# The second norm of a row tile in four pieces, over six steps of the output projection

## What was changed

The norm of a tile that starts at step N is queued like this: VectorE's statistics and ScalarE's root at N, VectorE's scale and shift and ScalarE's four pieces at N + 1, VectorE's four products at N + 2, ahead of that step's eviction, GpSimd's four adds at N + 2 and N + 3, two each, ahead of that step's add of the projection, the transposes and their copies at N + 4 (N + 2 before), the gate scores at N + 5 (N + 3 before). `y1` has four buffers in place of two; two of them lie where small constants and rows lay, so the load of `iota` moves to another place and to a later point of SyncE's queue. The steps N change, and a wait on `h2_p` is added ahead of the gate's sigmoid.

```diff
-NORM_STEP = {78: 0, 80: 1, 82: 2, 84: 3, 86: 4, 89: 5, 92: 6, 96: 7}
-LAST = 100
+NORM_STEP = {77: 0, 80: 1, 83: 2, 85: 3, 87: 4, 90: 5, 93: 6, 96: 7}
+LAST = 102
...
-        y1 = turn
+        y1 = [turn[0], turn[1], rowsA[:].bitcast(F32), modr[:]]
...
-        iota = rowsA[:, 0:256].bitcast(F32)
+        iota = small[:, 128:384].bitcast(F32)
...
-            s.wait_ge(u_mm, 48)
-            s.dma_start(iota, dram["iota"]).then_inc(iota_ld, 16)
             for t in range(4):
...
+            s.wait_ge(p_mm, 48)
+            s.dma_start(iota, dram["iota"]).then_inc(iota_ld, 16)
             s.wait_ge(mod_st, 16 * 16)
...
-        def pool_h2(g, t):
-            if t:
+        def pool_h2(g, t, k0):
+            if k0 == 0 and t:
                 g.wait_ge(t2_mm, 2 * t)
                 g.wait_ge(h2_st, 16 * t)
-            else:
+            elif k0 == 0:
                 g.wait_ge(iv_mm, 48)
-            for k in range(4):
+            for k in (k0, k0 + 1):
                 cs = slice(512 * k, 512 * (k + 1))
                 g.wait_ge(y1_v, 4 * t + k + 1)
-                g.tensor_tensor(h2tok[:, cs], y1[k % 2], sb[:, cs], ALU.add).then_inc(h2_p, 1)
+                g.tensor_tensor(h2tok[:, cs], y1[k], sb[:, cs], ALU.add).then_inc(h2_p, 1)
...
+                if p - 2 in NORM_STEP:
+                    pool_h2(g, NORM_STEP[p - 2], 0)
+                if p - 3 in NORM_STEP:
+                    pool_h2(g, NORM_STEP[p - 3], 2)
                 if w < 32:
                     pool_x1(g, w)
-                if p in NORM_STEP:
-                    pool_h2(g, NORM_STEP[p])
...
-                if p - 2 in NORM_STEP:
-                    pe_ln2(t, NORM_STEP[p - 2])
-                if p - 3 in NORM_STEP:
-                    pe_gate(t, NORM_STEP[p - 3])
+                if p - 4 in NORM_STEP:
+                    pe_ln2(t, NORM_STEP[p - 4])
+                if p - 5 in NORM_STEP:
+                    pe_gate(t, NORM_STEP[p - 5])
...
         def act_ln2(s, n):
             c = 8 * n
-            act_sqrt(s, n, c, 64 + c + 6)
             s.wait_ge(ln_v, 64 + c + 8)
+            if n == 0:
+                s.wait_ge(po_mm, 32)
             for k in range(4):
-                if 4 * n + k >= 2:
-                    s.wait_ge(h2_p, 4 * n + k - 1)
-                s.activation(y1[k % 2], x1s[n % 4][:, 512 * k:512 * (k + 1)], AF.Identity,
+                if n:
+                    s.wait_ge(h2_p, 4 * (n - 1) + k + 1)
+                s.activation(y1[k], x1s[n % 4][:, 512 * k:512 * (k + 1)], AF.Identity,
                              bias=lnc[:, c + 4:c + 5], scale=lnc[:, c + 3:c + 4]).then_inc(xn_a, 1)
...
+                if p - 1 in NORM_STEP:
+                    act_ln2(s, NORM_STEP[p - 1])
+                if p - 4 in NORM_STEP:
+                    act_t2(s, NORM_STEP[p - 4])
                 if p in NORM_STEP:
                     n = NORM_STEP[p]
-                    act_ln2(s, n)
-                if p - 2 in NORM_STEP:
-                    act_t2(s, NORM_STEP[p - 2])
+                    act_sqrt(s, n, 8 * n, 64 + 8 * n + 6)
...
-        def dve_ln2(v, n):
-            xt = x1s[n % 4]
-            v.wait_ge(x_add, wo_done(n))
-            dve_stats(v, n, xt, 64 + 8 * n)
+        def dve_scale(v, n):
+            dve_root(v, n, 64 + 8 * n)
             dve_shift(v, n)
+
+        def dve_y1(v, n):
             if n == 0:
                 v.wait_ge(cbs_ld, 32)
             for k in range(4):
                 v.wait_ge(xn_a, 4 * n + k + 1)
-                v.tensor_mul(y1[k % 2], y1[k % 2], cb1[:, 512 * k:512 * (k + 1)]).then_inc(y1_v, 1)
+                v.tensor_mul(y1[k], y1[k], cb1[:, 512 * k:512 * (k + 1)]).then_inc(y1_v, 1)
...
+                if p - 1 in NORM_STEP:
+                    dve_scale(v, NORM_STEP[p - 1])
+                if p - 2 in NORM_STEP:
+                    dve_y1(v, NORM_STEP[p - 2])
                 if STEPS <= p < STEPS + 32:
                     dve_wo(v, p - STEPS)
                 if p in NORM_STEP:
-                    dve_ln2(v, NORM_STEP[p])
+                    v.wait_ge(x_add, wo_done(NORM_STEP[p]))
+                    dve_stats(v, NORM_STEP[p], x1s[NORM_STEP[p] % 4], 64 + 8 * NORM_STEP[p])
```

More of the change, by code:

```diff
@@ L1243, in scalar_prog @@
                     act_sin(s, qk_unit(p - 7))
+                if p - 1 in NORM_STEP:
+                    act_ln2(s, NORM_STEP[p - 1])
+                if p - 4 in NORM_STEP:
+                    act_t2(s, NORM_STEP[p - 4])
                 if p in NORM_STEP:
                     n = NORM_STEP[p]
-                    act_ln2(s, n)
-                if p - 2 in NORM_STEP:
-                    act_t2(s, NORM_STEP[p - 2])
+                    act_sqrt(s, n, 8 * n, 64 + 8 * n + 6)
             s.wait_ge(gate_mm, 8)
+            s.wait_ge(h2_p, 32)
             s.activation(gsc, P[2][:, 0:64], AF.Sigmoid).then_inc(gate_sg, 1)
@@ L1333, in dve_stats, with dve_root @@
             v.tensor_scalar_add(lnc[:, c + 5:c + 6], lnc[:, c + 1:c + 2], EPS).then_inc(ln_v, 1)
+        def dve_root(v, n, first):
+            c = 8 * n
             v.wait_ge(ln_sqrt, n + 1 if first < 64 else 8 + n + 1)
@@ L1345, in dve_ln @@
             dve_stats(v, n, rsf[:, n * 2048:(n + 1) * 2048], 8 * n)
+            dve_root(v, n, 8 * n)
             dve_shift(v, n)
```

## The computation

```python
h = _layernorm(x, axis=-1) * (1 + ca) + sa
x = x + ga * attn(h)              # attn ends with  out @ Wo.T + bo
h = _layernorm(x, axis=-1) * (1 + cb) + sb     # the second norm
x = x + gb * ffn(h)               # gate, top 2 of 8 experts, and a shared expert

def _layernorm(x, axis=-1, eps=1e-5):
    m = jnp.mean(x, axis=axis, keepdims=True)
    v = jnp.var(x, axis=axis, keepdims=True)
    return (x - m) / jnp.sqrt(v + eps)
```

## Where the time went without the edit

| | before |
|---|---|
| median of 3 runs | 2041.51 us |
| profiled execution: its own time | 2030.17 us |
| its span on the slowest core (core 6) | 2028.6 us |
| spans of the 8 cores | 1984.4 to 2028.6 us |
| busy: PE / DVE / ACT / POOL | 68% / 30% / 19% / 14% |
| granted TensorE clock, mean of core 6 | 0.846 |
| matmuls of the output projection (L922) | from 654.9 to 873 us |

### Profiler output for the unedited kernel

One profiled execution on the slowest core, in us unless ns is written; L12 is line 12 of the kernel. 1 busy time (PEld: TensorE's weight loads), 2 busy tenths in 40 slices (PEclk: granted clock), 3 DMA queues, 4 the chain that ended last, 5 costly groups with the idle time before them and its releaser, 6 DMA issues.

```text
span 2028.6 us, 26487 instructions; the slowest of 8 cores (1984.4 to 2028.6 us)
## 1 busy us (share of the span) xinstructions
PE 1384.8 (68%) x7818; PEld 744.0 (37%) x7818; DVE 604.8 (30%) x1134; ACT 381.5 (19%) x632; POOL 287.1 (14%) x370
## 2 busy tenths in 40 slices
PE   0645888998756885739979587878877827624480
PEld 0422322333222332314435465656666603211230
DVE  1622665530444543441035011011011002130333
ACT  0411333320133222211024121111121100000000
POOL 1000000000000224431030111101111000121123
PEclk9867989999877987869999688989888959766785
DMA  9799876479933534259876677778977799999997
GB/s 198 156 145 170 147 135 118 91 123 179 135 63 99 109 108 142 83 137 172 168 211 235 125 117 132 134 136 151 159 129 133 128 167 228 165 272 172 281 263 228
DMA packets 82477, 316.74 MB, mean 156 GB/s; under 512 B 18464, under 2 KB 18720, under 8 KB 68016
## 3 DMA queue, kind: packets, MB, share of 16 engines
q0 software_dynamic: 41008, 218.26, 60.8%
q1 hardware_dynamic: 32128, 80.00, 12.7%
q10 hardware_dynamic: 9216, 16.78, 3.0%
HBM read 448.81 MB, written 55.61 MB: 249 GB/s over the span
## 4 chain that ended last, share of the span: by engine, by line
PE 38%; DMA 34%; DVE 10%; issue 7%; another core or an unknown queue 4%; ACT 4%; POOL 2%; DVEq 0%; SPq 0%; ACTq 0%; POOLq 0%
DMA ring<-wup 10%; PE pb L1081 9%; PE pb L874 6%; PE pb L958 5%; DMA AW<-wmod 5%; DMA w2r<-wdn 4%; PE pb L922 4%; DMA yd<-RS 3%; PE pb L816 3%; PE pb L1111 2%; PE pb L1056 2%; DMA few<-ebias 2%; DVE invhl L1413 2%; DMA out<-AW 2%
## 5 line engine op out<-in xcount | busy, mean ns | idle before, releaser
L1081 PE MATMUL pb<-ring,RS 128*128 x2048 | 292.0, 287 | 68.5 <-DVE rowsA L1651 41.8
L1081 PEld LDWEIGHTS pb<-ring,RS 128*128 128x128 bf16 x2048 | 205.2, 101 | 129.3 <-issue 83.0
L1111 PE MATMUL pb<-w2r,R 128*128 x512 | 127.3, 412 | 138.0 <-DMA w2r<-wdn 103.7
L1081 PE MATMUL pb<-ring,AW 128*128 x896 | 135.6, 290 | 25.4 <-DVE rowsA L1651 14.3
L1111 PEld LDWEIGHTS pb<-w2r,R 128*128 128x128 bf16 x512 | 53.2, 104 | 211.8 <-issue 160.3
L874 PE MATMUL pb<-R,RS 128*128 128x512 bf16 x512 | 124.3, 399 | 4.3 <-ACT R L1157 4.3
L714 POOL DMA_DIRECT2D ring<-wup x128 | 67.9, 539 | 384.0 <-PE pb L1081 382.6
L1663 DVE TENSOR_TENSOR RS<-pb,AW 128x512 f32<-128x512 f32 x92 | 61.4, 687 | 194.7 <-DMA AW<-dmod 90.9
L958 PE MATMUL pb<-RS,AW 128*128 128x512 bf16 x512 | 112.3, 382 | 9.8 <-DMA AW<-sw1i 6.5
L1081 PEld LDWEIGHTS pb<-ring,AW 128*128 128x128 bf16 x896 | 92.2, 103 | 49.0 <-issue 33.7
L739 POOL DMA_INDIRECT AW<-yd,posI x64 | 63.0, 985 | 229.9 <-DMA out<-AW 118.1
(11 more groups left out here) (206 smaller groups left out, 1738.4 us busy)
## 6 DMA issues: line engine op xcount, KB each, us to landing
ring<-wup POOLq DMA_DIRECT2D x128, 512.0 KB, 21.3
AW<-wmod POOLq DMA_DIRECT2D x24, 2048.0 KB, 18.6
w2r<-wdn POOLq DMA_DIRECT2D x32, 1024.0 KB, 39.0
yd<-RS SPq DMA_DIRECT2D x92, 256.0 KB, 12.5
RS<-xin SPq DMA_DIRECT2D x8, 1024.0 KB, 30.1
R<-x1d SPq DMA_DIRECT2D x8, 1024.0 KB, 7.8
x1e<-R SPq DMA_DIRECT2D x8, 1024.0 KB, 5.6
AW<-x1e ACTq DMA_DIRECT2D x32, 256.0 KB, 11.3
```

Source lines behind the costliest of these rows:

```text
L1081: ins = t.matmul(P[i // 2][:, (i % 2) * 256:(i % 2) * 256 + 256], hg[b][:, k * 128:(k + 1) * 128], ring[k][:, bass.ds(off[b], 256)], start ...
L1111: ins = t.matmul(P[n % 8], hb[b][:, k * 128:(k + 1) * 128], w2r[(8 * p + k) % NDN][:, bass.ds(off[b], 512)], start=(k == 0), stop=(k == 7))
```

## Forecast, written ahead of the run

The prediction took a latency chain, no engine, as the limit of the output projection from step 78. Fed steps and norms gave 60 us less, 8 us taken back: 2041.5 - 52 = 1990 us, range 1976 to 2014.

## On the chip

The kernel now needs 2.7% less time.

The median after is 1982.17 us against 2038.95 us before (four runs each; the runs of before now include one more). The ratio is 0.9725, 95% interval 0.9657 to 0.9793: between 42 and 70 us less. One run in four of each kernel fell into a slower state of the chip, and the ratio is taken over the other three. The profiled execution's span on its slowest core is 1975.3 us (2028.6 before), and the median of the eight cores' spans 1962.0 us (2010.8).

A forecast was written before the change was run, and what follows sets the result against it.

The forecast's parts named there:

- The step that failed: Output projection from step 78: VectorE's norm block delays evictions, TensorE's three banks run dry; one two-step tile takes 19.3 us.
- Four buffers so that ScalarE need not wait for GpSimd: Second norm in the output projection: four buffers let ScalarE write all pieces without waiting for GpSimd; no size given.
- Transposes four steps later: Second norm: transposes four steps after the statistics instead of two, so their wait for GpSimd should mostly be over.
- The sum: Output projection from 737.38: 17 steps at 3.9 us, 66 us, plus six norms, 10 us; ends near 814, 60 us less.
- 8 us for waits: Taken back from 60 us: GpSimd's wait for the first row tile's reload, 7.13 us, and one or two transpose waits.
- The last tile's chain stays: After the final projection matmul, the last tile's chain remains as before; no saving was counted there.
- All that follows shifts earlier whole: After the projection, including the 27.03 us load of the shared expert's weights: everything moves earlier unchanged.
- Slower, if all four reloads were exposed and the transposes kept their old pace: GpSimd's late pieces delay every reload, 7.13 us each, transpose waits unchanged: near 2063 us; chance of slower 0.03.

## Afterwards

### Why the time came out as forecast, and where the reasoning was wrong

The forecast was 1990 us, in 1976 to 2014; the time was 1982.17 us. The size was right, the cause that was named for it was not, so the hit is in part luck: the sum adds up TensorE's own steps when it is fed, and that time is the same whichever wait a change removes. The main cause of the gain is that TensorE no longer waits, in its own queue, for the transposes and gate scores of the second norm: those waits fell from 63.7 to 23.1 us on the slowest core. With fewer waits TensorE's granted clock rose from 0.80 to 0.96 of 2.4 GHz as well, and it was busy 11.5 us less. It took two parts of the change, the late transposes and gate scores (with ScalarE's copies of the transposes ahead of its part of the next norm) and the four buffers. With these two alone and the norm left in one block in each queue, the stretch from the first matmul of the output projection to the first of the shared expert was 203.0 us, against 250.6 before and 201.9 with the whole change: 47.6 of the 48.7 us.

- **The step that failed: VectorE cannot evict the next block of the projection until its block of statistics and products ends, and TensorE, with three banks, runs dry.** The order of VectorE's queue was read rightly, but not what it cost. In the trace before, TensorE's projection matmuls waited for no eviction; every large wait in the projection was at a transpose or a gate score, and VectorE's evictions waited 49.8 us for TensorE. With the block whole, late transposes and four buffers, TensorE waited 0.9 to 3.9 us for evictions, by core. Cutting the block over six steps (with the steps shifted) moved the stretch from 203.0 to 201.9 us with four buffers, within the spread of the cores, and from 222.1 to 223.7 us with two. The list of TensorE's own waits before would have shown this, and the chain of waits before too: the forecast read the 19.3 us from one tile's statistics to the next in it, and between these two stand ScalarE's copies, the gate scores and the projection step behind them:

```profile
801.71 1.91 ACT RS L1211 x2
...
803.76 0.57 PE pb L949 x16
804.33 6.01 PE pb L922 x16
```

- **The loop that was missed.** A gate score needs ScalarE's copies of the transposes, and those stood behind ScalarE's part of the next tile's norm, which needs VectorE's statistics, which follow a projection block that TensorE had finished only shortly before. So one tile's gate score waited for the next tile's norm. From 250.6 us, moving only the two copies ahead of that norm took the stretch to 229.2 us; moving only the gate scores two steps later took it to 229.6 us; both together, with the transposes later as well, gave 222.1 us. The Trainium skill ("Perfetto Trace Analysis", section "Optimization Strategy") says to take the gaps on the engine of interest and find the instruction that updates the semaphore it waits on. The trace agrees: 30.7 us of TensorE's waits end with the copies. One look further is needed here, at what stood ahead of the copies in their own queue.
- **Four buffers so that ScalarE need not wait for GpSimd: right, but weighed too lightly.** The forecast gave it no term of its own. Alone it is worth 17.8 us of the stretch (232.8 us); taken out of the kernel after, 21.8 us come back (223.7 us). ScalarE then waits 40.5 us for buffers, and its copies, and with them the gate scores, are late again (35.6 us on TensorE).
- **Transposes four steps later, their wait "mostly over": right.** With late transposes, two buffers and the block whole, only the last tile's transposes waited, 12.0 us. With the whole change those ahead of the last projection step waited 7.7 us, against 18.2 before.
- **The sum: 17 steps at 3.9 us and six norms at 1.6 us, 76 us, and 8 us for waits.** Measured from step 79 to the last projection matmul: 84.6 us, against 84. That the last 8 us fit so closely is luck: they were put on the reload of a row buffer and one or two waits of the transposes. Two reloads were exposed to GpSimd (7.70 and 6.86 us, one of 6.64 us before), but the 7.7 us that TensorE waited are five waits of 1.1 to 1.9 us ahead of transposes, none as long as a reload. And two steps behind a wait still took 4.9 and 5.3 us, for which the sum had no term.
- **The last tile's chain stays: nearly.** From the start of the last projection matmul to the shared expert it grew by 2.0 us. VectorE now works the products of the seventh tile ahead of the last eviction: TensorE was through at 822.5 us and the eviction began at 825.1 us; before, 873.8 and 873.96 us. From that matmul to the shared expert it took 31.8 us before, 33.8 us with the whole change and 31.4 us with late transposes, four buffers and the block whole. The cut gains 3.8 us in the projection, up to the start of that matmul, and gives 2.4 us back there.
- **All that follows shifts earlier whole: right.** The load of the shared expert's weights took 27.09 us against 27.03, and the shared expert 115.4 against 115.6 us.
- **Slower, if all four reloads were exposed and the transposes kept their old pace:** two reloads were exposed, and the transposes' waits did not stay but fell, from 18.2 to 7.7 us in the projection.

The times differ by 56.8 us, the stretch by 48.7 us and the median core span by 48.8 us. The remaining 8 us lie inside the interval of the ratio, and no run assigns them to anything. Whether the copies ahead of the next norm and four buffers alone, without the late transposes, would do as well was not tried.

### What to carry to other kernels

When an engine idles behind a chain, list that engine's own waits by instruction first, and for each releaser look at what stood ahead of it in its own queue: a cheap instruction queued behind the next tile's long block can stop the whole pipeline. Move consumers that come too early further back in the waiting engine's queue, and give hand-over pieces enough buffers that the engine in the middle never blocks; here these two were worth 28.5 and 17.8 us alone and 47.6 us together. Cutting the block itself over many steps was the larger edit and brought 1 us that cannot be told from the spread.

### What the runs showed of the hardware

VectorE's products and GpSimd's adds of the second norm slow each other when they overlap. VectorE's products in the kernel after, by result tile (shortest/median/longest ns):

```profile
L1476 DVE TENSOR_TENSOR R<-R,RS x16: 679/694/1667, 741.2 to 833.0; 128x512 f32<-128x512 f32 x16
L1476 DVE TENSOR_TENSOR rowsA<-rowsA,RS x8: 692/1704/1758, 743.3 to 833.7; 128x512 f32<-128x512 f32 x8
L1476 DVE TENSOR_TENSOR modr<-modr,RS x8: 678/1485/1755, 745.0 to 835.3; 128x512 f32<-128x512 f32 x8
```

The same operation on the same shape takes 0.69 us alone and up to 1.76 us beside GpSimd's add, whose own time goes from 1.26 to 1.72 us. With four buffers the third and fourth product meet the adds of the first two: all 32 products take 37.2 us in place of 29.1, most of the 9.1 us by which VectorE's busy time grew (613.9 against 604.8 us). With two buffers the last product of a tile met an add already, 1.50 us. The Trainium skill ("SBUF — State Buffer", section "Who interferes with whom") says that a VectorE instruction with two SBUF inputs contends with a GpSimd instruction that reads SBUF; the trace agrees, with 1.7 against 0.69 us. What it costs in time no run separates. At the last eviction two products of 1.75 us each stand ahead of it.
